# GpSimd: a second fill between the groups of one scatter, and the loads of the other scatter's ring

**Trace summary.** How to read it: one execution, slowest core, us unless ns; L and a number is a source line. 1 busy time by engine, 2 the same in 40 slices (tenths; PEclk the granted TensorE clock), 3 DMA queues, 4 the chain that set the end, 5 groups by cost and what they waited for, 6 DMA issues and landing times.

```text
span 6463.4 us, 83861 instructions
## 1 busy us (share of the span) xinstructions
PE 4805.6 (74%) x23649; PEld 3412.1 (53%) x23649; DVE 4620.6 (71%) x5654; ACT 2191.7 (34%) x4386; POOL 2935.6 (45%) x3070
## 2 busy tenths in 40 slices
PE   8826999985888933377774777777768999974648
PEld 4415888864776823233332666666656555861213
DVE  9796776435877869899997888888875000149796
ACT  5623443433554333355553222222205000133223
POOL 0077777777777177785000777777740000000000
PEclk9999999997999955699996888887778999967777
DMA  9993444436899299854233666666641444126574
GB/s 237 267 242 91 140 139 137 140 117 218 292 296 310 108 330 331 280 162 123 71 74 100 214 216 219 216 219 216 217 115 48 138 153 152 45 69 218 175 228 128
DMA packets 695981, 1161.93 MB, mean 180 GB/s; under 512 B 268057, under 2 KB 483586, under 8 KB 681701
## 3 DMA queue, kind: packets, MB, share of 16 engines
q1 hardware_dynamic: 333451, 557.26, 30.2%
q0 software_dynamic: 128608, 306.51, 15.1%
q10 hardware_dynamic: 233594, 293.96, 13.1%
HBM read 672.47 MB, written 484.93 MB: 179 GB/s over the span
## 4 chain that ended last, share of the span: by engine, by line
DVE 30%; PE 29%; POOL 18%; issue 12%; DMA 6%; ACTq 2%; ACT 1%; SPq 1%; DVEq 0%; POOLq 0%
POOL slots_by_block_pair L967 13%; PE psall L1718 8%; PE psall L1567 8%; DVE arena L2276 6%; DVE arena L2286 6%; DVE arena L2247 6%; DMA arena<-table_x,arena 4%; POOL arena L1009 4%; PE psall L1651 3%; DVE arena L2340 3%; DVE arena L2483 3%; ACTq L1155 1%; POOL idle L969 1%; PE psall L1425 1%; PE psall L1682 1%
## 5 line engine op out<-in xcount | busy, mean ns | idle before, releaser
L1009 POOL DMA_INDIRECT arena<-table_x,arena x856 | 955.3, 1116 | 826.1 <-DMA arena<-slots_by_src 521.3
L967 POOL DMA_INDIRECT slots_by_block_pair<-arena x806 | 828.1, 1027 | 580.2 <-DVE arena L2032 314.0
L1628 PE MATMUL psall<-arena 128*65 128x313 f32 (+1 forms) x2800 | 866.5, 452 | 265.3 <-DVE arena L2286 265.3
L998 POOL DMA_INDIRECT slots_by_src<-arena,pos_s x806 | 915.6, 1136 | 257.2 <-issue 225.3
L1651 PE MATMUL psall<-arena 128*125 128x256 f32 x1712 | 577.4, 510 | 351.1 <-DVE arena L2340 351.1
L1166 ACT ACTIVATE arena<-psall 128x250 f32<-128x250 f32 (+2 forms) x1002 | 327.1, 368 | 1453.4 <-PE psall L1663 1049.8
L1567 PE MATMUL psall<-arena 128*128 128x250 f32 x2880 | 653.8, 386 | 178.7 <-DVE arena L2227 85.3
L1628 PEld LDWEIGHTS psall<-arena 128*65 128x65 f32 (+1 forms) x2800 | 336.7, 130 | 794.1 <-DVE arena L2286 407.2
L1534 PE MATMUL psall<-shared_w,arena 128*128 128x256 f32 x3264 | 750.4, 383 | 1.5 <-DVE arena L2181 1.5
L1567 PEld LDWEIGHTS psall<-arena 128*128 128x128 f32 x2880 | 552.9, 195 | 280.1 <-issue 213.3
L1651 PEld LDWEIGHTS psall<-arena 128*125 128x125 f32 x1712 | 438.2, 263 | 467.1 <-DVE arena L2340 371.0
(11 more groups left out here) (326 smaller groups left out, 7198.6 us busy)
## 6 DMA issues: line engine op xcount, KB each, us to landing
arena<-slots_by_src SPq DMA_DIRECT2D x107, 1040.0 KB
filters<-arena ACTq DMA_DIRECT2D x204, 520.0 KB, 2.7
arena<-filters POOLq DMA_DIRECT2D x160, 520.0 KB, 5.7
slots_by_src<-shared_on SPq DMA_DIRECT2D x8, 9230.0 KB, 80.0
weights_out<-arena ACTq DMA_DIRECT2D x125, 320.0 KB, 3.0
arena<-counts SPq DMA_DIRECT2D x50, 781.5 KB, 4.4
counts<-arena ACTq DMA_DIRECT2D x125, 312.5 KB
weights_in<-arena ACTq DMA_DIRECT2D x125, 312.5 KB
```

The costliest lines, as they stand in the source:

```text
L967: G.indirect_dma_start(slots_c, bass.IndirectOffsetOnAxis(ap=pos_c[:, j, q:q + 1], axis=0), rec_c[:, c, :], None).then_inc(s["scattered_c" ...
L998: G.indirect_dma_start(slots_s, bass.IndirectOffsetOnAxis(ap=pos_s[:, c:c + 1], axis=0), ring_s[:, g % SLOTS, c % TG, :], None).then_inc(r ...
L1009: G.indirect_dma_start(hg[:, f % 2, j, :], None, t_x1, bass.IndirectOffsetOnAxis(ap=pay_s[:, f % 2, j, S_IDX:S_IDX + 1].bitcast(I32), axis ...
L1628: last = MM(ps[gat_bank(n, wn, h_, c)][0:F + 1, 0:z - a], rows, g["e1"][:, q % g["RE"], a:z], start=(b == 0), stop=(b == NT - 1))
```

**Old kernel.**

| | before |
|---|---|
| median of three runs | 6460.24 us (6446.44 to 6465.31) |
| profiled execution, its own time | 6465.36 us |
| its span | 6463.4 us |
| GpSimd (POOL) busy | 2935.6 us, 45% of the span |
| TensorE (PE) busy | 4805.6 us, 74% |
| VectorE (DVE) busy | 4620.6 us, 71% |
| granted TensorE clock, mean | 0.873 |
| share of POOL in the chain that ended last | 18% |
| share of the first scatter (L967) in that chain | 13% |
| share of the fill behind it (L969) in that chain | 1% |

**Task.**

```python
h = jnp.maximum(_layernorm(x, axis=-1), 0.0)
x = x + _L0_gnn_ref(h, edge_index, L0_gnn_W, ...)        # attention over edge_index
...
filt = jax.nn.silu(rbf @ Wf1 + bf1) @ Wf2 + bf2          # layer 1, one row per edge
msg = x[col] * filt
agg = jax.ops.segment_sum(msg, row, num_segments=x.shape[0])
```

**Change tried.** Behind each group of four transfers of the first scatter GpSimd runs two fills of the 128x256 tile `idle`, where it ran one; it waits for each to be done. In the second scatter GpSimd itself issues all 202 loads of the ring, two groups ahead. Before, it issued those of the groups 0 to 63 and 106 to 201, SyncE those of the groups 64 to 105, and ahead of group 106 GpSimd waited until the count stage had used its last tile.

```diff
-S2_EARLY = 16 * SLOTS
-assert S2_EARLY <= 4 * NT + 7 - SLOTS
-S2_LATE = S2_G - 24 * SLOTS
...
-        def by_pool(g):
-            return g < S2_EARLY or g >= S2_LATE
...
         def ring_done(sl):
-            return 16 * sum(by_pool(k) + min(TG, EC - TG * k) for k in range(sl, S2_G, SLOTS))
+            return 16 * sum(1 + min(TG, EC - TG * k) for k in range(sl, S2_G, SLOTS))
         def ring_count(g):
-            return sum(by_pool(k) + min(TG, EC - TG * k) for k in range(g % SLOTS, g + 1, SLOTS))
+            return sum(1 + min(TG, EC - TG * k) for k in range(g % SLOTS, g + 1, SLOTS))
...
-            sp.wait_ge(s["sorted_s"], 1)
-            for g in range(S2_EARLY, S2_LATE):
-                sp.wait_ge(ringed[g % SLOTS], 16 * ring_count(g - SLOTS))
-                sp.dma_start(ring_s[:, g % SLOTS, :, :], vf[:, TG * g:TG * (g + 1), :]).then_inc(fst[g % SLOTS], 16)
...
                     settle(G.memset(idle[:, :], 0.0))
+                    settle(G.memset(idle[:, :], 0.0))
...
             def own_load(g):
-                if g < S2_EARLY:
-                    pool.wait_ge(fst[g % SLOTS], 16 * (g // SLOTS + 1))
+                pool.wait_ge(fst[g % SLOTS], 16 * (g // SLOTS + 1))
...
             for g in range(S2_G):
-                if g == S2_LATE:
-                    pool.wait_ge(s["cb_mm"], 1 + T1)
-                    for k in (g, g + 1):
-                        own_load(k)
-                if by_pool(g):
-                    if g + 2 < (S2_EARLY if g < S2_EARLY else S2_G):
-                        own_load(g + 2)
-                    pool.wait_ge(ringed[g % SLOTS], 16 * (1 + (ring_count(g - SLOTS) if g >= SLOTS else 0)))
-                else:
-                    pool.wait_ge(fst[g % SLOTS], 16 * (FILTERS + (g - S2_EARLY) // SLOTS + 1))
+                if g + 2 < S2_G:
+                    own_load(g + 2)
+                pool.wait_ge(ringed[g % SLOTS], 16 * (1 + (ring_count(g - SLOTS) if g >= SLOTS else 0)))
```

**Estimate beforehand.** It took the first scatter, paced by GpSimd's own instructions, to bound the kernel: 92 us for the second fill, less 10 us of long transfers, net plus 82 us, giving 6542 us, range 6500 to 6590.

**Outcome.** New time over old: 1.0131, so slower.

The changed kernel takes 6542.51 us (median of 6 runs, 6528.96 to 6544.93), the kernel before 6453.62 us in the same comparison (6 runs, 6446.44 to 6465.31). The ratio is 1.0131, 95% interval 1.0118 to 1.0145: 1.3% slower. That is 85 us by the ratio and 89 us between the two medians.

A forecast was written before the change was run, and what follows sets the result against it.

The forecast's parts named there:

- The step on pacing: First scatter: GpSimd's own instructions set the pace, about 5.7 us a group, 1165 us for 204 groups; VectorE waits for it.
- The size of the term: First scatter: second fill costs 67 us of work, with 0.12 us of gap each 92 us in all; net plus 82 us.
- the credit of 10 us: First scatter: long transfers hold 55 us, and the pause of the second fill may take 10 us off them.
- The upper estimate of 124 us for the fill: First scatter: 124 us if each second fill cost as much gap as the one before a transfer, 0.28 us.
- The strongest way to the other side: First scatter: queue's draining sets pace, fill hides, 55 us of long transfers vanish, 6405 us; chance 0.06 for over 0.3% faster.
- GpSimd's loads and the missing stop: Second scatter: gains nothing; a 505.3 us wait leaves slack for 42 more loads of 0.57 us and the later start.

**Why the prediction was right.**

**The cause.** The kernel became slower because of the second fill in the first scatter. Put in alone it gave 1.0129 times the time before (1.0112 to 1.0146), against 1.0131 for the whole change; the loads and the stop of the second scatter, changed alone, gave 0.9980 (0.9971 to 0.9990). GpSimd issues the 806 transfers of the first scatter one behind another with nothing to wait for, so each item added to its list lengthens it: 1163.8 us became 1249.0 us. VectorE had been waiting 87 us for the result and now waits 153 us. That is 66 us more and not 85, since the trace of the changed kernel starts the scatter 22 us earlier; between two traces that start it 4 us apart, one with the second fill in the other scatter and one with it in this one, the wait grows from 87.5 to 171.4 us. No later stage grows by more than 1 us. The same fill placed in the second scatter left the time at 0.9995 (0.9985 to 1.0005).

**The step on pacing.** The prediction read the scatter as paced by the engine: 0.96 us a transfer, 0.30 us between, 0.33 us of fill. (A group of common transfers takes 5.35 us by these numbers; the 5.7 us that it names is the mean, with the long ones.) The direction holds both ways: a fill more lengthens the scatter by 85 us, and without any fill it is 50 us shorter and the kernel 40 us faster. That is less than the 71 us of fills that went, since the transfers then took 21 us more.

**The size of the term.** The prediction put 92 us on the second fill (67 us of work and 0.12 us of gap each), took 10 us off for shorter long transfers, and came to plus 82 us for the kernel. Measured in the scatter: 69.6 us of work, 11.7 us of gap (0.06 us each) and 5 us more in the transfers, 1 us more in the first fill and 2 us less of gaps ahead of the transfers, which makes the 85 us by which the stage grew. So two of its terms were off and nearly cancelled: the gap was half of what was assumed, and the credit of 10 us was a debit of 5. The mechanism was right; that the forecast of 6542 us met the measured 6542.51 us so closely is in part luck, also because it was counted from 6460 us where the kernel before took 6453.62 us in this comparison. The upper estimate of 124 us for the fill did not come about: behind the first fill the second one starts after 0.05 us, and since two transfers with nothing between them stand 0.30 us apart, the 0.28 us ahead of a transfer isn't a price of the fill before it.

**The strongest way to the other side** was that the draining of the transfers' queue sets the pace, so that the second fill is hidden and the 55 us of long transfers go. It did not happen: the transfers took 833 us instead of 828 us. A sign of it exists at the other end only: with no fill at all they took 849.5 us.

**The second scatter.** The prediction said that GpSimd's loads and the missing stop gain or cost nothing, since the first gather waits 505 us for its data. Changed alone they gave 0.9980 (0.9971 to 0.9990), so no cost and a gain of 6 to 19 us whose place isn't shown. The slack is less sure than one trace made it look. In the traces of the three other changed kernels that kept the stop (second fill alone, no fill, second fill in the second scatter), one transfer lasted 379 to 500 us and used up most of it. What protects the end is that the load of the gather's data waits for two things, the second scatter and the attention. In the kernel before (first row), SyncE waits 66.6 us for the last of the attention and not at all for the scatter. With only the second fill added it waits 44.9 us for the scatter and then 21.7 us for the attention, the same 66.6 us:

```profile
SPq L541 <- ACT arena L1058: 66.6, 1, 66.6
...
SPq L838 <- DMA slots_by_src<-arena,pos_s: 44.9, 1, 44.9
SPq L541 <- ACT arena L1059: 21.7, 1, 21.7
```

The scatter came 21.7 us ahead of the attention's end, which is all the slack that was left in that execution; it was 21.8 us with no fill and 35.2 us with the fill in the second scatter.

**What to carry to other kernels.**

Where a trace shows an engine issuing a long run of small transfers with nothing to wait for, and the next stage waiting for the last of them, its instruction list is the critical path: count the items and multiply by what one takes in the timeline. Before adding a gap for a new item, ask which instruction the gap belongs to: here a transfer had its 0.28 to 0.30 us ahead of it whatever ran before, and the new fill brought only 0.06 us of its own. Ask also whether the same instruction could stand in a stretch that isn't on the path; here it cost nothing there (0.9995). And a wait read in one trace is the slack of one execution only: here a single transfer beside a busy VectorE took up to 500 us in three of six traces.

**What the runs showed of the hardware.**

In three of the six traces a single indirect transfer of GpSimd lasted hundreds of us while VectorE ran without a pause: 489.7 us in the kernel with the second fill alone, 499.7 us in the one with no fill, 379.5 us in the one with the fill in the other scatter. These three keep GpSimd's stop ahead of group 106 of the second scatter. It did not happen in the kernel before, which keeps the stop as well, nor in the two without it (the changed kernel, and the one with the loads and the stop changed alone). Those two had only 57 and 53 transfers left for the attention stage, the other four 114 to 128. In the kernel with the second fill alone, GpSimd's timeline around it:

```profile
2889.49 2.62 POOL L999 DMA_INDIRECT slots_by_src<-arena,pos_s  x1 [0.30 <-issue]
...
2893.61 489.70 POOL L999 DMA_INDIRECT slots_by_src<-arena,pos_s  x1 [0.30 <-issue]
3383.62 0.96 POOL L999 DMA_INDIRECT slots_by_src<-arena,pos_s  x1 [0.30 <-issue]
```

and VectorE's at its end:

```profile
3380.82 1.63 DVE L2277 SCALAR_TENSOR_TENSOR arena<-arena,as 128x625 f32<-128x625 f32 x2
3383.72 1.46 DVE L2287 SCALAR_TENSOR_TENSOR arena<-arena 128x1250 f32<-128x1250 f32 x1 [1.27 <-issue]
```

and VectorE's groups from 2893 to 3383 us (busy us, mean ns | idle before):

```profile
L2277 DVE SCALAR_TENSOR_TENSOR arena<-arena,as 128x625 f32<-128x625 f32 x334 | 272.5, 852 | 0.0
L2287 DVE SCALAR_TENSOR_TENSOR arena<-arena 128x1250 f32<-128x1250 f32 x167 | 240.9, 1443 | 0.0
```

The transfer began at 2893.6 and ended at 3383.3 us, within VectorE's first idle stretch of 1.27 us; from 2893 to 3383 us VectorE ran 501 instructions with no idle time. The other two traces show the same: the transfers end at 3275.2 and 3302.2 us, within idle stretches of VectorE of 2.14 and 1.32 us that begin near 3274.4 and 3301.4 us. Around such a transfer, many others of this stage take about 2.6 us instead of 0.96 us. Beside the maxima, where VectorE is busy for 362 of 423 us but with other instructions, their mean stays at 0.967 us.

A run of VectorE without a pause isn't enough to hold a transfer so long. In the kernel before VectorE runs the same two instructions with 0.9 us of idle time in 280 us, and the transfers of that stage pass, at a mean of 2.15 us (VectorE from 2715 to 2995 us, then GpSimd from 2690 to 3010 us):

```profile
L2276 DVE SCALAR_TENSOR_TENSOR arena<-arena,as 128x625 f32<-128x625 f32 x191 | 158.0, 873 | 0.9 <-PE psall L1628 0.9
L2286 DVE SCALAR_TENSOR_TENSOR arena<-arena 128x1250 f32<-128x1250 f32 x96 | 140.5, 1463 | 0.0
...
L998 POOL DMA_INDIRECT slots_by_src<-arena,pos_s x116 | 249.5, 2151 | 35.3 <-issue 34.7 <-POOL idle L1000 0.6
```

What starts such a hold in one execution and not in another is open.

The page "SBUF — State Buffer" of the Trainium skill (section "Who interferes with whom") says that VectorE and GpSimd share a port pair, and that where a two-port mode of VectorE contends with GpSimd, whoever issues first has the pair for the whole instruction while the other blocks. Whether the instructions here ran in such a mode, or need that pair in another way, no run shows. The traces fit with interference between the two engines (a mean of 2.15 us beside the attention, 0.967 us beside the maxima). But a hold of 490 us is far longer than any one VectorE instruction in it, about 1.4 us, so one instruction's turn at the ports doesn't explain it. That VectorE is what held the transfer is inferred from its end in VectorE's first idle stretch in three of three cases; no run changed VectorE's instructions to test it. Whether the idle stretch let the transfer through, or the transfer getting through made the idle stretch, the traces can't tell.
